# Attended values and row sums one step behind the scores in place of two, and outputs closed in steps 7 and 10

### What does this kernel compute?

```
logits = q @ k.T / sqrt(32) + log_of_edge          # 1024 x 1024
p      = exp(logits - rowmax(logits))              # the edge factor is multiplied in after exp
out    = (p @ v) / p.sum(axis=-1)                  # attended values, row sums
L0: hidden + out @ Wo + bo, then layernorm and a feed-forward of 1024
L1: x + out
L3: layernorm(x + out @ Wo.T + bo)
```

### What does the change do?

Attended values and row sums of step s are issued in step s + 1, where they were issued in step s + 2. What is keyed to `LAG` follows: the copy of the attended values on ScalarE comes one step earlier, and one step's work, not two, trails the last step. The first half of the outputs of L1 and L3 is closed in step 7 of the next batch, not in step 8, and in L1 and L3 two of the scores for maxima move from step 7 to step 8. The three buffers of weighed tiles stay.

```diff
-LAG = 2
+LAG = 1
 P_SLOTS = 3
...
 V_STEPS = (7, 9)
-CLOSE_STEPS = (8, 10)
+CLOSE_STEPS = (7, 10)
 MAX_STEPS = {"L0": ((0,) + (4,) * 7 + (3,) * 4 + (16, 4, 2, 2),) * 2,
-             "L1": ((4,) * 6 + (2, 4, 2, 4, 2, 2, 16, 2, 2, 4), (4,) * 7 + (2, 4, 2, 4, 4, 12, 2, 2, 4))}
+             "L1": ((4,) * 6 + (2, 2, 4, 4, 2, 2, 16, 2, 2, 4), (4,) * 7 + (2, 4, 2, 4, 4, 12, 2, 2, 4))}
```

### Where does the old version spend its time?

One profiled execution on the slowest core, in us unless ns is written; L12 is line 12 of the kernel. 1 busy time (PEld: TensorE's weight loads), 2 busy tenths in 40 slices (PEclk: granted clock), 3 DMA queues, 4 the chain that ended last, 5 costly groups with the idle time before them and its releaser, 6 DMA issues. The chain is left out here.

```text
span 5459.7 us, 69240 instructions
## 1 busy us (share of the span) xinstructions
PE 4965.9 (91%) x25376; PEld 2564.7 (47%) x25376; DVE 3899.3 (71%) x5654; ACT 2455.8 (45%) x2912; POOL 2545.4 (47%) x1331
## 2 busy tenths in 40 slices
PE   7999999999999998999999999789889999999997
PEld 3454544545453544444444444377744444444443
DVE  6857575757566535778787887577668787878885
ACT  3535454453535342444444444455524444444443
POOL 2425353443525253556665566310035565656566
PEclk8999999999999998999999999899979999999998
DMA  5223131322323203233332332233243232413230
GB/s 141 71 71 89 57 96 53 86 80 63 90 64 83 71 21 105 62 93 87 87 107 66 96 87 79 85 108 124 85 105 94 59 93 76 110 52 103 67 100 30
DMA packets 353178, 449.60 MB, mean 82 GB/s; under 512 B 63987, under 2 KB 228211, under 8 KB 352843
## 3 DMA queue, kind: packets, MB, share of 16 engines
q1 hardware_dynamic: 352842, 445.17, 29.6%
HBM read 222.89 MB, written 68.52 MB: 53 GB/s over the span
## 5 line engine op out<-in xcount | busy, mean ns | idle before, releaser
L1447 POOL TENSOR_TENSOR L_probs<-L_probs,L_edge_t 128x1024 f32<-128x1024 f32 x768 | 1876.8, 2446 | 1900.8 <-ACT L_probs L1014 1823.7
L1183 DVE TENSOR_REDUCE L_max_part<-L_small 128x1 f32<-128x512 f32 x2928 | 1904.0, 685 | 517.1 <-PE L_small L719 459.5
L719 PE MATMUL L_small<-L_k_stack,L_q_stack 96*128 96x512 f32 (+1 forms) x2928 | 1361.5, 507 | 45.6 <-DVE L_max_part L1183 23.9
L1014 ACT ACTIVATE L_probs<-L_big 128x1024 f32<-128x1024 f32 x768 | 787.2, 1025 | 1248.1 <-PE L_big L751 1243.6
L1230 DVE TENSOR_TENSOR L_probs<-L_big,L_edge_t 128x1024 f32<-128x1024 f32 x768 | 937.0, 1220 | 419.6 <-ACT L_big L1014 385.0
L751 PE MATMUL L_big<-L_q_stack,L_k_stack 98*128 98x512 f32 (+1 forms) x3072 | 980.0, 426 | 176.0 <-DVE L_probs L1230 72.6
L719 PEld LDWEIGHTS L_small<-L_k_stack,L_q_stack 96*128 96x128 f32 (+1 forms) x2928 | 525.9, 189 | 835.0 <-DVE L_max_part L1183 454.0
L767 PE MATMUL L_pv<-L_probs,L_v 128*32 128x512 f32 x6144 | 838.6, 618 | 2.7 <-POOL L_probs L1447 2.7
L773 PE MATMUL L_rowsum<-L_probs,ones 128*32 128x512 f32 x6144 | 818.0, 605 | 0.0
L1014 ACT ACTIVATE L_big<-L_big 128x1024 f32<-128x1024 f32 x768 | 781.5, 1018 | 52.6 <-PE L_big L751 51.8
L751 PEld LDWEIGHTS L_big<-L_q_stack,L_k_stack 98*128 98x128 f32 (+1 forms) x3072 | 537.8, 193 | 508.0 <-DVE L_probs L1230 170.9
(11 more groups left out here) (135 smaller groups left out, 4505.6 us busy)
## 6 DMA issues: line engine op xcount, KB each, us to landing
L_edge_t<-adj_turned SPq DMA_DIRECT2D x256, 256.0 KB, 5.9
L_q_stack<-L_split_hi SPq DMA_DIRECT2D x384, 128.0 KB, 2.4
L_k_stack<-L_split_hi SPq DMA_DIRECT2D x384, 128.0 KB, 2.4
L_adj<-in_adj SPq DMA_DIRECT2D x128, 256.0 KB, 3.1
adj_turned<-L_edge_t SPq DMA_DIRECT2D x128, 256.0 KB, 2.1
L_adj<-in_adj SPq DMA_DIRECT2D x64, 512.0 KB, 3.5
L_q_stack<-L_split_lo SPq DMA_DIRECT2D x192, 128.0 KB, 2.4
L_k_stack<-L_split_lo SPq DMA_DIRECT2D x192, 128.0 KB, 2.4
```

Source lines behind the costliest of these rows:

```text
L719: pe.matmul(tile[:, :], qs[g][0:k_max, c // HC, h, c % HC * P:(c % HC + 1) * P], ks[g][0:k_max, h, mh * HALF:(mh + 1) * HALF], start=True, ...
L1014: act.activation(out, tile[:, :], ACT.Exp).then_inc(exp_done, 1)
L1183: dve.tensor_reduce(max_part[i][:, row, mh:mh + 1], tile[:, :], AX.X, ALU.max).then_inc(max_taken, 1)
L1447: pool.tensor_tensor(pr, pr, et[:, mc, None, nh * HALF:(nh + 1) * HALF].to_broadcast([P, 2, HALF]), ALU.mult).then_inc(probs_ready[0], 1)
```

### What were the times without the change?

| what | value |
|---|---|
| median of 3 runs | 5454.5 us (5451.34 to 5463.29) |
| the profiled execution, time and span | 5461.52 us, 5459.7 us |
| mean granted TensorE clock | 0.962 of full speed |
| TensorE matmul busy | 4965.9 us (91%) |
| VectorE, ScalarE, GpSimd busy | 3899.3 (71%), 2455.8 (45%), 2545.4 us (47%) |
| attended values L767, 6144 matmuls | 838.6 us busy, 2.7 us idle before them |
| row sums L773, 6144 matmuls | 818.0 us busy, 0.0 us idle before them |
| scores L751, 3072 matmuls | 980.0 us busy, 176.0 us idle before them |
| scores for maxima L719, 2928 matmuls | 1361.5 us busy, 45.6 us idle before them |
| GpSimd weighing L1447, 768 times | 1876.8 us busy, 2446 ns each |

### Faster or slower?

Slower: a run takes 0.71% more time than it did.

| what | before | after |
|---|---|---|
| median | 5463.29 us (5 runs, 5451.34 to 5470.6) | 5493.39 us (5 runs, 5491.79 to 5503.51) |
| ratio, 95% interval | | 1.0071 [1.0055, 1.0087] |
| span of the profiled execution | 5459.7 us | 5491.1 us |
| mean granted TensorE clock | 0.962 | 0.958 |
| TensorE matmul busy | 4965.9 us | 4969.6 us |

The kernel became slower by 0.7%. Of the 31.4 us of span, 27.7 are time in which TensorE is not busy. These are the lines of the page of the kernel after that answer to the table of before: group of instructions, count, busy time and mean of one, then the idle time just before them and what ended most of it.

A forecast was written before the change was run, and what follows sets the result against it. The prediction took TensorE, busy 91% of the span, to bound the kernel. From 5454.5 us it took off 9 us gained at chain starts and added 5 us of lost slack: about 5450 us, range 5430 to 5472.

The forecast's parts named there:

- 0.8 us left, no wait: L0's steady steps: GpSimd ends a weighed tile at 893.75, TensorE would ask at 894.53, so 0.8 us slack and no wait.
- The stop at the phase change: L1 and L3, once per batch after GpSimd's reciprocals: TensorE waits 0.3 to 0.7 us, 16 times, some 5 us lost.
- adverse case: L3 and L1: GpSimd weighs late in two places a batch, 1 us or more each, 30 us; 5475 us; slower 0.20.
- The gain: Chain starts: first pair fills TensorE's idle time, 0.9 us in each of L0's 8 batches, 1 us each L1, L3; 9 us.
- The close in step 7: Closing outputs in step 7 moves an equal tile through the same two score buffers; counted as nothing.

### Why was the prediction wrong?

The forecast was 5450 us, a little faster. The kernel takes 5493.39 us, a ratio of 1.0071 [1.0055, 1.0087]; it is slower by some 30 us, and outside the range of 5430 to 5472. Attended values one step behind the scores in place of two are "one step behind" below, and batches are counted from 0.

**The main cause.** GpSimd weighs half of each step's tile and also does small and slow work of other kinds in the same in-order list: layer norm terms, the reciprocals, scaling and shifting the outputs. In some places a batch this makes a weighed tile late. Two steps behind, TensorE has the pair of the step before to do, 1.9 us of ready work, and hardly ever stops for GpSimd (2.7 us in 4 stops). One step behind, it asks for the late tile itself: 73.3 us in 44 stops. With GpSimd's other work taken out of the way and the attended values still one step behind, the kernel took 5447.72 us, 45.7 less; the same relief two steps behind gave 5446.01 us, where the moved close and maxima without it had given 5448.21. So one step behind costs 45.2 us with GpSimd's late work in the way (ratios to the kernel before 1.0071 and 0.998) and 1.7 us without (0.9983 and 0.9985); in the spans of the profiled executions it is 47.5 and 6.8 us. The relieved kernels multiply in L0 where the layer norm takes the power -0.5, so they compute other numbers; that part of the work was left out and not only moved.

**"0.8 us left, no wait" was the step that failed.** The forecast read the slack from two steady steps, in which GpSimd only weighs, and carried it to all 768. In those there was no stop: in the trace after, the tile done at 900.77 is asked for at 901.21. But each of batches 1 to 6 of L0 has two steps in which GpSimd stands behind VectorE's statistics for 2.40 us and then takes 1.7 us for the next input's layer norm terms, and there TensorE stopped for 2.26 or 2.27 us, 12 times. L0 was booked as free of stops; it lost 24.3 us, the most of all layers. The trace before held these stops: in one such step TensorE took the older attended values at 901.58 and GpSimd ended the next tile at 903.85, 2.27 us later. L0's last batch, without these two, still took 4.9 us longer, nearly all of it in its second phase, where shorter stops for GpSimd add up.

**The stop at the phase change was seen and put too low.** Behind the wait for the reciprocals GpSimd weighs two tiles late, in L1 and L3. The forecast had TensorE ask some 0.7 us before the first is ready and wrote 16 times 0.3 to 0.7 us as "some 5 us", the low end of 4.8 to 11.2. The mechanism is right. The reading was not: in the trace before, TensorE takes the attended values at that place at 2578.45, and the tile is ready at about 2580.0, 1.6 us later. After the change the stop there is 1.85 us. In L1 these stops were 0.3 to 2.3 us, 8.9 us in sum; in L3 they were 2.8 us, where they had been 2.7 before.

**L3's step 14 was missed.** Six stops of 3.8 us come from the weighing of step 13 behind the layer norm terms and a 2.39 us shift. The forecast's adverse case named GpSimd's small operations and in-order waits in L3 and L1, at 1 us each and 5475 us in all, which is above the end of its own range. That was the right mechanism, too small, without L0, and slower was given only a fifth of the chances. L3 as a whole came out even, 1418.2 us before and after, as the moved close and maxima gave back what one step behind took: with these two alone its part took 1412.4 us. How much of the 5.8 us between are the stops is not shown: with the relief 4.2 us of it stayed.

**The clock was taken as given.** L0 is busy for 14.9 us more after the change with the same 9368 matmuls. Attended values behind a stop of 2.27 us took 1.93 us in place of 1.06, that is at the lower of the two levels, 1.2 GHz, and 10 of the 12 such stops in steps 6 and 11 were followed by such a spell. It shows by batch: after the change batches 2 to 5, with a spell behind both stops, took 256.0 to 256.7 us each, and batches 1 and 6, with the same two stops and a spell behind only the second, 251.3 and 250.8; before, these six took 249.1 to 253.3. The Trainium skill, page "TensorE: Matmul & The Clock Gate", section "HAM oscillation — how this bites in real kernels", describes the pattern in a kernel that waits for its transfers: TensorE stands between bursts of matmuls, its clock falls, and the next burst begins slowly. The trace agrees for stops behind GpSimd, 1.93 against 1.06 us. It also shows that the pause alone doesn't decide: a stop of 2.31 us at the turned inputs in the kernel before was followed by a low clock in only one of six batches. Why the same length of stop was dearer after the change is not shown.

**The gain was there, and smaller.** A chain of steps that starts one step earlier was to give 0.9 us in each batch of L0, by filling idle time at its start. At the start it gave more: in batch 4 the stretch to step 3 took 13.4 us with one more pair, 1.9 us of work, where it took 13.8 us without it. But at the end of the batch the shorter tail only brings TensorE earlier to the first layer norm transposes of the feed-forward (L863), which wait for ScalarE: 12.2 us of idle before, 20.0 after, from 0.59 to about 1.77 us in most batches. The forecast followed the tail only to the last attended values, not to what TensorE waits for next. The stretch to step 3 and the one from the last step to the next batch together came to 4.0 us less in batches 0 to 6, from 1.2 less to 0.2 more, where 0.9 each had been counted.

**The close in step 7 was counted as nothing.** With it and the moved maxima alone, the attended values still two steps behind, the kernel took 5448.21 us against 5458.51, ratio 0.998 [0.9969, 0.9991]. They are worth some 10 us of their own, 5 to 17 by the interval, which hid part of what one step behind costs: 47.5 us of span, not 31.4. Which of the two gives it was not run.

### What carries over to other kernels?

How far a consumer runs behind its producer is a reserve against the producer's worst step, not its usual one. Before it is shortened, list what else stands in the producer's in-order queue in every step of the period, with what it waits for itself, and take the slack from the worst of these. A longer lag that costs no buffer is cheap (the kernel here has three slots in both cases); if it must be shortened, first move the late work behind the item the consumer waits for, and look at what the consumer will ask for next once the stop is gone. The trace before the change has the numbers: for each step, the time at which the consumer takes the older item, against the time at which the producer ends the newer one. Where several steps in a row read late, they are not to be added up, since the first stop lets the producer catch up: in batch 2 of L3 the rows of before read 3.9, 4.1, 2.9 and 4.7 us late in four steps running, and after the change, in which the earlier close helped too, TensorE stopped once, for 3.85 us.

### What did the runs show of the hardware?

A stop of some 2.3 us on TensorE could cost twice its length, through the clock behind it. In the kernel after, the first eight steps of a batch in L0 hold one such stop; from the first weighing to the ninth they took 33.7 us in batches 1 and 6, where the clock stayed up behind it, and 36.1 and 36.0 us in batches 4 and 5, which had the same low spell at their start and a second one behind the stop. The granted clock in the trace was either 0.5 or 1.0 of full speed, 1.2 or 2.4 GHz. So the price of a stop differs between batches of the same code, and a forecast by lengths of stops alone can be off by as much again.
